# First-layer tile 0 in scaled float16 parts, and new queue orders, in a two-layer graph kernel

## The chip, the cores and the metric

The kernel runs on 8 cores of one Trainium2 chip, one batch element on each core; the cores do not exchange data. The time is the device time of the slowest core, in microseconds (us).

## What is computed

Per batch element x is 1024 x 256 and adj is 1024 x 1024, all float32. The reference, without its helpers:

```
t    = adj @ x;  out = relu(t @ kernel) * mask      # mask: rows of x that are not all zero
x1   = layernorm(x + out)
deg  = sum(adj, axis=-1);  agg = (adj @ x1) / max(deg, 1e-6)
out  = relu(concat([x1, agg]) @ W.T)
result = layernorm(x1 + out)
```

## The kernel before, in words

The 1024 rows are 8 tiles of 128. The products are taken in another order than in the reference: first y = x @ kernel, then adj @ y; and z = x1 @ (second half of W), then adj @ z.

To keep float32 accuracy at float16 speed, a matrix is scaled by a power of two and split in a high and a low float16 part, and a product is the sum of three: high by high, high by low, low by high (high_y_high, high_y_low, low_y_high in the first layer, lines 304 to 334; aggregate1 in the second, line 336; each block of 128 columns k is one instruction each). For an adjacency tile i the split goes through four engines:

- ScalarE, abs_adj(i) (line 550): absolute values with a sum per row, once the tile is loaded;
- TensorE, sum_magnitudes(i) (line 280): one small product that spreads a bound of the tile's size;
- VectorE, set_scale(i) (line 701): the power of two from it;
- GpSimd, adj_high(i) (line 199): the high part; then VectorE, adj_low(i) (line 716): the low part.

BEFORE (line 41) lets each sum_magnitudes wait for the scale ahead of it in SUMS. y is projected in float32 or rounded float32 pieces into four PSUM banks (project_y, project_y_heads, project_y_rests); its scale y_s comes from the sums of abs_x over the four pieces of the transposed x (sum_x, end_sum_x, scale_of_y); y_high (line 566) is made on ScalarE, y_low (line 711) on VectorE.

Tile 0 of the first layer is the exception: aggregate_plain (line 290) multiplies adj tile 0 as it was loaded by a float32 copy of y (keep_y on ScalarE and VectorE), relu_first and add_x_first finish it without scales. Tile 0's own split is made late, for the second layer only: SUMS has column 0 last, and abs_adj(0), adj_high(0) and adj_low(0) stand near the ends of their queues.

After tile i of the first layer: add_x, sums, variance, negate_mean, inverse_root on VectorE, root on ScalarE, norm0 on GpSimd (line 203) give x1; x1_high (ScalarE) and x1_low (VectorE) split it, and a DMA transposes the parts into x1t. Tile 0's transpose is issued by ScalarE (transpose_first, line 604), the others by SyncE in order, after the first has landed (lines 171 to 175). project_uz_high and project_uz_low (lines 377 and 388) form u and z; take_z, z_low, take_u read them out. divide, residual, sums, variance, root, inverse_root and norm1 finish a tile; the last tile's columns go in three parts (divide_part and so on), and four stores write the result.

Each engine runs its list of calls in order; the lists are written out call by call, at the end of each engine's function. The loads are all issued by SyncE at the start: k, four pieces of x transposed, adjacency tiles 0 to 3, W, tile 4, x, tiles 5 to 7 (lines 159 to 168).

Of the kernel before, what the change touches and what calls it, by code (L numbers as in the profile page):

```python
# [4 lines left out]
P = 128  # L5


def graph_layers(nc: bass.Bass, adjt: bass.AP, x: bass.AP, xt: bass.AP, k0: bass.AP, w1: bass.AP, out: bass.AP):
# [8 lines left out]
    F = x.shape[2]  # L17
# [22 lines left out]
    SUMS = [1, 2, 3, T, 4, 5, 6, 7, 0]  # L40
# [5 lines left out]
    with ctx:  # L46
# [27 lines left out]
        y, rel0 = sb("y", [P, T, F + 2]), sb("rel0", [P, F])  # L74
# [12 lines left out]
        kept0 = sb("kept0", [P, 1])  # L87
# [41 lines left out]
        yf_ready = sems("yf_ready", PIECES)  # L129
# [3 lines left out]
        rel0_ready, kept0_ready = sem("rel0_ready"), sem("kept0_ready")  # L133
        up_ready, eps0_first, eps0_ready, xup_ready, inv_w_ready = sem("up_ready"), sem("eps0_first"), sem("eps0_ready"), sem("xup_ready"), sem("inv_w_ready")
        y_done, yh_ready, yl_ready = sem("y_done"), sem("yh_ready"), sem("yl_ready")
        adjh_ready, adjl_ready, wh_ready, wl_ready = sem("adjh_ready"), sem("adjl_ready"), sem("wh_ready"), sem("wl_ready")
        agg0_done, pre0_first, pre0_ready, x1_ready = sem("agg0_done"), sem("pre0_first"), sem("pre0_ready"), sem("x1_ready")
# [45 lines left out]
        def _(pool):  # L183
# [12 lines left out]
            nc.gpsimd.memset(y[:, :, F:F + 2], 1.0).then_inc(consts, 1)  # L196
            nc.gpsimd.memset(col(eps0, 0), LN_EPS / X1_UP ** 2).then_inc(eps0_first, 1)
# [15 lines left out]
            xt_round(1)  # L213
            adj_high(1)
# [3 lines left out]
            adj_high(4)  # L218
            norm0(1)
            adj_high(5)  # L220
# [6 lines left out]
            adj_high(0)  # L227
# [4 lines left out]
        def _(pe):  # L232
# [57 lines left out]
            def aggregate_plain(first, end):  # L290

                if first == 0:
                    pe.wait_ge(adj_loaded[0], 16)
                for k in range(first, end):
                    if k % PER == 0:
                        pe.wait_ge(yf_ready[k // PER], 1)
                    last = nc.tensor.matmul(agg_ps[0][:, 0:F + 1], adj_block(adj_in, 0, k), y[:, k, 0:F + 1], start=(k == 0), stop=(k == T - 1))  # L297
                if end == T:
                    last.then_inc(agg0_done, 1)

            def high_y_high(i, first, end):
                if first == 0:
                    pe.wait_ge(adjh_ready, i)
                    if i == 1:
                        pe.wait_ge(masked_ready, 1)
                        pe.wait_ge(kept0_ready, 1)
                    if i == 2:
                        pe.wait_ge(pre0_first, 1)
                        pe.wait_ge(xup_ready, 1)
                    if i == 3:  # L310
                        pe.wait_ge(rel0_ready, 1)
                        pe.wait_ge(deg_kept_ready, 1)
# [766 lines left out]
```

## Time and profile before

| | |
|---|---|
| time, three runs | 74.99, 75.66, 76.31 us (median 75.66) |
| the profiled execution | 75.64 us |
| its span, slowest core (core 5) | 73.9 us; cores 71.8 to 73.9 |
| busy on core 5 | TensorE 66.5, VectorE 51.3, ScalarE 35.4, GpSimd 17.7 us |
| granted TensorE clock | 0.985 to 1.000 of full |
| DMA | 9.27 MB |

The span goes from the first to the last instruction of a core; the rest of the execution's time lies around it. In the rows PE is TensorE, PEld its weight loads, DVE VectorE, ACT ScalarE, POOL GpSimd, SP SyncE; a q behind a name is the engine's DMA issue. A timeline row gives the start and the duration in us, engine, line, operation, output<-inputs, shapes and count; brackets give the idle time before it and what ended that. Durations of matmuls in the timeline overlap their followers; the chain gives them without the overlap.

### The profile page before, as it was taken

Reading aid. Unit: us, or ns where it says so; the run is one execution under the profiler, and the core shown is the slowest. Engines: PE = TensorE matmul, PEld = TensorE weight load, DVE = VectorE, ACT = ScalarE, POOL = GpSimd, SP = SyncE. Lnnn points to the kernel's source line nnn. Section 1 sums busy time; section 2 is a strip of 40 time slices with the busy share of each in tenths; the row PEclk is TensorE's granted clock in tenths of the full one; section 3 lists DMA queues with packets and bytes.
Section 4 is the critical chain, followed back from the end, with each engine's and each line's share of the span. In section 5 each row is a group of like instructions: output and inputs, shape, how many; then the busy total and the mean of one; then the engine's idle time right before and its main releaser. Section 6 shows DMA issues by size and latency. Waiting matters only on the chain.

```text
span 73.9 us, 1586 instructions; the slowest of 8 cores (71.8 to 73.9 us)
## 1 busy us (share of the span) xinstructions
PE 66.5 (90%) x563; PEld 53.0 (72%) x563; DVE 51.3 (69%) x173; ACT 35.4 (48%) x83; POOL 17.7 (24%) x33
## 2 busy tenths in 40 slices
PE   4999979999999999939999999999999999999500
PEld 3758869888688885815887576758658888889400
DVE  0062245999899987998699799434013999998960
ACT  5264635899897497574905335626033041120110
POOL 5000330062926198179020710330000000000000
PEclk9999999999999999999999999999999999999999
DMA  0799899999999960800113203004200000007312
GB/s 0 244 201 221 233 306 308 324 308 357 328 322 337 318 110 0 80 5 0 35 36 71 60 15 67 0 10 85 56 0 0 0 9 0 0 0 288 142 61 81
DMA packets 7095, 9.27 MB, mean 125 GB/s; under 512 B 4656, under 2 KB 4912, under 8 KB 6960
## 3 DMA queue, kind: packets, MB, share of 16 engines
q1 hardware_dynamic: 6544, 9.05, 43.2%
q10 hardware_dynamic: 544, 0.13, 1.6%
q8 instruction: 4, 0.07, 0.4%
q14 instruction: 3, 0.02, 0.2%
HBM read 7.08 MB, written 1.05 MB: 110 GB/s over the span
## 4 chain that ended last, share of the span: by engine, by line
PE 67%; DMA 16%; DVE 8%; issue 2%; SPq 2%; ACT 1%; DVEq 0%
DMA xt_in<-xt 10%; PE agg_ps L325 7%; PE agg_ps L319 7%; PE agg_ps L331 7%; DMA x1t<-x_parts 6%; PE agg_ps L297 5%; PE uz_ps L385 4%; PE uz_ps L392 4%; PE uz_ps L386 4%; PE agg_ps L353 4%; PE agg_ps L354 4%; PE agg_ps L352 4%; PE sum_ps L354 2%; PE sum_ps L353 2%; PE tr_ps L354 2%
## 5 line engine op out<-in xcount | busy, mean ns | idle before, releaser
L201 POOL TENSOR_SCALAR adj_h<-adj_in,scale 128x1024 f16<-128x1024 f32 x8 | 10.0, 1250 | 8.8 <-DVE scale L703 8.6
L597 ACT ACTIVATE std<-moments,eps 128x1 f32<-128x1 f32 x16 | 4.6, 292 | 14.4 <-DVE moments L746 14.4
L719 DVE SCALAR_TENSOR_TENSOR adj_l<-adj_in,scale,adj_h 128x1024 f16<-128x1024 f32 x8 | 10.1, 1266 | 0.0
L554 ACT ACTIVATE adj_l<-adj_in 128x1025 bf16<-128x1025 f32 x8 | 8.4, 1052 | 1.0 <-DMA adj_in<-adjt 1.0
L206 POOL TENSOR_SCALAR x<-pre,less_mean,rstd 128x256 f32<-128x256 f32 x8 | 5.3, 670 | 14.8 <-DVE less_mean L750 8.8
L331 PE MATMUL agg_ps<-y_h,adj_l 128*128 128x257 f16 x56 | 8.7, 273 | 0.0
L325 PE MATMUL agg_ps<-y_l,adj_h 128*128 128x256 f16 x56 | 8.0, 272 | 0.0
L319 PE MATMUL agg_ps<-y_h,adj_h 128*128 128x257 f16 x56 | 7.9, 273 | 0.0
L783 DVE SCALAR_TENSOR_TENSOR z_l<-uz_ps,z_h 128x256 f16<-128x256 f32 x8 | 3.4, 421 | 5.9 <-ACT z_h L612 5.9
L385 PE MATMUL uz_ps<-w_h,x1t 128*128 128x512 f16 x16 | 6.1, 380 | 1.2 <-DMA x1t<-x_parts 1.2
L353 PE MATMUL agg_ps<-z_l,adj_h 128*128 128x256 f16 x24 | 6.5, 273 | 0.0
L352 PE MATMUL agg_ps<-z_h,adj_h 128*128 128x256 f16 x24 | 6.5, 272 | 0.0
L354 PE MATMUL agg_ps<-z_h,adj_l 128*128 128x256 f16 x24 | 6.5, 272 | 0.0
L612 ACT ACTIVATE z_h<-uz_ps 128x256 f16<-128x256 f32 x8 | 3.1, 381 | 7.0 <-PE uz_ps L392 6.9
L741 DVE BATCH_NORM_STATS2 stats<-pre 128x6 f32<-128x256 f32 x15 | 6.3, 419 | 0.1
L319 PEld LDWEIGHTS agg_ps<-y_h,adj_h 128*128 128x128 f16 x56 | 5.2, 97 | 1.6 <-POOL adj_h L201 0.2
L331 PEld LDWEIGHTS agg_ps<-y_h,adj_l 128*128 128x128 f16 x56 | 5.3, 98 | 1.1
L386 PE MATMUL uz_ps<-w_h,x1t 128*128 128x512 f16 x16 | 6.1, 379 | 0.0
L325 PEld LDWEIGHTS agg_ps<-y_l,adj_h 128*128 128x128 f16 x56 | 5.2, 97 | 0.7
L602 ACT ACTIVATE x_parts<-x 128x256 f16<-128x256 f32 x8 | 3.3, 409 | 4.5 <-POOL x L206 4.5
L779 DVE TENSOR_TENSOR x_parts<-x,x_parts 128x256 f16<-128x256 f32 x8 | 3.8, 481 | 1.6 <-ACT x_parts L602 1.5
L401 PE MATMUL agg_ps<-warm 128*128 128x256 f16 x17 | 3.8, 419 | 1.1 <-DVE warm L877 1.1
(122 smaller groups left out, 159.9 us busy)
## 6 DMA issues: line engine op xcount, KB each, us to landing
adj_in<-adjt SPq DMA_DIRECT2D x8, 512.0 KB, 13.1
xt_in<-xt SPq DMA_DIRECT2D x4, 256.0 KB, 5.4
x_in<-x SPq DMA_DIRECT2D x1, 1024.0 KB, 16.6
w_in<-w SPq DMA_DIRECT2D x1, 512.0 KB, 12.8
out<-res SPq DMA_DIRECT2D x1, 512.0 KB, 3.1
k_in<-k SPq DMA_DIRECT2D x1, 256.0 KB, 3.6
out<-res SPq DMA_DIRECT2D x1, 256.0 KB, 2.4
out<-res SPq DMA_DIRECT2D x2, 128.0 KB, 1.9
```

The source lines that it names most:

```text
L201: nc.gpsimd.tensor_scalar(adj_h[:, i], adj_in[:, i, 0:N], col(scale, i), 1.0, ALU.mult, ALU.mult).then_inc(adjh_ready, 1)
L319: nc.tensor.matmul(agg_ps[i % 3][:, 0:F + 1], adj_block(adj_h, i, k), y_h[:, k, 0:F + 1], start=(k == 0), stop=False)
L325: nc.tensor.matmul(agg_ps[i % 3][:, 0:F], adj_block(adj_h, i, k), y_l[:, k], start=False, stop=False)
L331: last = nc.tensor.matmul(agg_ps[i % 3][:, 0:F + 1], adj_block(adj_l, i, k), y_h[:, k, 0:F + 1], start=False, stop=(k == T - 1))
L352: nc.tensor.matmul(bank[:, 0:F], adj_block(adj_h, i, k), z_h[:, k], start=(k == 0), stop=False)
L353: nc.tensor.matmul(bank[:, 0:F], adj_block(adj_h, i, k), z_l[:, k], start=False, stop=False)
L354: last = nc.tensor.matmul(bank[:, 0:F], adj_block(adj_l, i, k), z_h[:, k], start=False, stop=(k == T - 1))
L385: nc.tensor.matmul(uz_ps[i % 2][:], x1t[:, i, 0, k], w_h[:, k], start=(k == 0), stop=False)
L386: nc.tensor.matmul(uz_ps[i % 2][:], x1t[:, i, 1, k], w_h[:, k], start=False, stop=False)
L554: nc.scalar.activation(adj_l[:, i, 0:N + 1].bitcast(bf16), adj_in[:, i, 0:N + 1], ACT.Abs, accum_out=col(mag, i)).then_inc(mag_ready[i], 1)
L719: nc.vector.scalar_tensor_tensor(adj_l[:, i, 0:N], adj_in[:, i, 0:N], col(scale, i), adj_h[:, i], ALU.mult, ALU.subtract).then_inc(adjl_re ...
L741: nc.vector.bn_stats(stats[:, layer, i], pre1[:, i] if layer else pre0[:, i]).then_inc(stats_ready[layer], 1)
```

## The change

Tile 0 of the first layer is done like the others: its three float16 products replace the float32 product, with scale, eps0, x_up and mask as for tiles 1 to 7. The float32 copy of y is gone; y_high reads PSUM. abs_adj(0), adj_high(0) and adj_low(0) move to the head of their queues; SUMS begins with column 0. Removed are keep_y, relu_first, keep_first_row, add_x_first, one step of degrees and two memsets; added are units(0), epsilon(0) and x_scaled(0). All queue orders but SyncE's are new. The functions:

```diff
-    SUMS = [1, 2, 3, T, 4, 5, 6, 7, 0]
+    SUMS = [0, 1, 2, 3, T, 4, 5, 6, 7]
...
 
-            def aggregate_plain(first, end):
-
-                if first == 0:
-                    pe.wait_ge(adj_loaded[0], 16)
-                for k in range(first, end):
-                    if k % PER == 0:
-                        pe.wait_ge(yf_ready[k // PER], 1)
-                    last = nc.tensor.matmul(agg_ps[0][:, 0:F + 1], adj_block(adj_in, 0, k), y[:, k, 0:F + 1], start=(k == 0), stop=(k == T - 1))
-                if end == T:
-                    last.then_inc(agg0_done, 1)
-
...
             def high_y_high(i, first, end):
                 if first == 0:
-                    pe.wait_ge(adjh_ready, i)
+                    pe.wait_ge(adjh_ready, i + 1)
                     if i == 1:
                         pe.wait_ge(masked_ready, 1)
-                        pe.wait_ge(kept0_ready, 1)
                     if i == 2:
-                        pe.wait_ge(pre0_first, 1)
-                        pe.wait_ge(xup_ready, 1)
-                    if i == 3:
-                        pe.wait_ge(rel0_ready, 1)
-                        pe.wait_ge(deg_kept_ready, 1)
-                    if i > 3:
-                        pe.wait_ge(pre0_ready, i - 3)
+                        pe.wait_ge(xup_ready, PER)
+                    if i > 2:
+                        pe.wait_ge(pre0_ready, i - 2)
                         pe.wait_ge(deg_kept_ready, i - 2)
                 for k in range(first, end):
-                    if i == 1 and k % PER == 0:
+                    if i < 2 and k % PER == 0:
                         pe.wait_ge(yh_ready, k // PER + 1)
                     nc.tensor.matmul(agg_ps[i % 3][:, 0:F + 1], adj_block(adj_h, i, k), y_h[:, k, 0:F + 1], start=(k == 0), stop=False)
...
                 if first == 0:
-                    pe.wait_ge(adjl_ready, i if i else T)
+                    pe.wait_ge(adjl_ready, i + 1)
                     if i == 0:
-                        pe.wait_ge(scale_ready[0], 1)
+                        pe.wait_ge(scale_ready[SUMS[-1]], 1)
                     elif i < 3:
                         pe.wait_ge(yl_ready, 2 + i)
                     elif i < LATE:
...
 
-            def keep_y(p):
-                act.wait_ge(y_done, p + 1)
-                nc.scalar.activation(y[:, pair(p), 0:F], y_pair(p), ACT.Copy).then_inc(yf_ready[p], 1)
-
             def y_high(p):
                 if p == 0:
                     act.wait_ge(ys_ready, 1)
-                act.wait_ge(yf_ready[p], 1)
-                nc.scalar.activation(y_h[:, pair(p), 0:F], y[:, pair(p), 0:F], ACT.Copy, scale=y_s[:]).then_inc(yh_ready, 1)
-
-            def relu_first():
-                act.wait_ge(kept0_ready, 1)
-                act.wait_ge(agg0_done, 1)
-                nc.scalar.activation(rel0[:], agg_ps[0][:, 0:F], ACT.Relu, scale=kept0[:]).then_inc(rel0_ready, 1)
+                act.wait_ge(y_done, p + 1)
+                nc.scalar.activation(y_h[:, pair(p), 0:F], y_pair(p), ACT.Copy, scale=y_s[:]).then_inc(yh_ready, 1)
 
             def x_scaled(i):
 
-                act.wait_ge(up_ready, i)
-                if i == 1:
-                    act.wait_ge(xtr_done, 2)
+                act.wait_ge(up_ready, i + 1)
+                if i < PER:
+                    act.wait_ge(xtr_done, i + 1)
                 else:
                     act.wait_ge(x_loaded, 16)
-                source = x_ps[:, 1] if i == 1 else x_in[:, i]
+                source = x_ps[:, i] if i < PER else x_in[:, i]
                 nc.scalar.activation(x_up[:, i], source, ACT.Copy, scale=col(up, i)).then_inc(xup_ready, 1)
...
-                if i == 1:
+                if i == 0:
                     dve.wait_ge(masked_ready, 1)
                 dve.wait_ge(agg0_done, i + 1)
-                dve.wait_ge(xup_ready, i)
+                dve.wait_ge(xup_ready, i + 1)
                 nc.vector.scalar_tensor_tensor(pre0[:, i], agg_ps[i % 3][:, 0:F], col(masked, i), x_up[:, i], ALU.max, ALU.add).then_inc(pre0_ready, 1)
```

GpSimd's queue:

```diff
             xt_round(1)
+            adj_high(0)
             adj_high(1)
             adj_high(2)
             adj_high(3)
             norm0(0)
             adj_high(4)
+            adj_high(5)
             norm0(1)
-            adj_high(5)
             adj_high(6)
             adj_high(7)
             norm0(2)
             norm0(3)
             norm0(4)
             norm0(5)
-            adj_high(0)
             norm0(6)
             norm0(7)
```

The new order of TensorE, after the warm-up, to the projection of tile 4 (behind it come the rest of the second layer's blocks, tile 5 ending with blocks 6 and 7 two blocks into tile 6, then the last tile's parts as before):

```
project_y(0,0); project_y(0,1); project_y(1,0); project_y_heads(2,0); project_y_rests(2,0); sum_x(0); 
sum_x(1); sum_x(2); sum_x(3); end_sum_x(); project_y(1,1); project_y_heads(2,1); sum_magnitudes(0); 
sum_rows(0); project_y_rests(2,1); project_y_heads(3,0); project_y_rests(3,0); project_y_heads(3,1); 
transpose_x(0); project_y_rests(3,1); transpose_x(1); sum_magnitudes(1); sum_rows(1); high_y_high(0,0,2); 
sum_rows(2); high_y_high(0,2,6); sum_rows(3); sum_rows(4); sum_rows(5); sum_rows(6); sum_rows(7); 
high_y_high(0,6,8); high_y_low(0,0,6); sum_magnitudes(2); high_y_high(1,0,4); high_y_low(0,6,8); 
low_y_high(0,0,2); high_y_high(1,4,8); high_y_low(1,0,4); low_y_high(0,2,4); sum_magnitudes(3); 
high_y_low(1,4,6); low_y_high(0,4,8); high_y_low(1,6,8); high_y_high(2,0,2); sum_magnitudes(T); 
high_y_high(2,2,6); low_y_high(1,0,2); high_y_high(2,6,8); low_y_high(1,2,4); high_y_low(2,0,4); 
low_y_high(1,4,6); high_y_low(2,4,6); low_y_high(1,6,8); high_y_low(2,6,8); high_y_high(3,0,2); 
sum_magnitudes(4); high_y_high(3,2,8); low_y_high(2,0,2); high_y_low(3,0,4); low_y_high(2,2,6); 
high_y_low(3,4,6); low_y_high(2,6,8); high_y_low(3,6,8); high_y_high(4,0,8); high_y_low(4,0,4); 
sum_magnitudes(5); low_y_high(3,0,2); high_y_low(4,4,8); low_y_high(3,2,6); low_y_high(4,0,2); 
low_y_high(3,6,8); low_y_high(4,2,6); high_y_high(5,0,4); sum_magnitudes(6); project_uz_high(0); 
sum_magnitudes(7); low_y_high(4,6,8); high_y_high(5,4,8); project_uz_low(0); high_y_low(5,0,2); 
high_y_high(6,0,4); high_y_low(5,2,6); high_y_high(6,4,8); high_y_high(7,0,4); high_y_low(5,6,8); 
high_y_low(6,0,8); high_y_high(7,4,6); aggregate1(0,0,1); low_y_high(5,0,4); project_uz_high(1); 
low_y_high(5,4,8); project_uz_low(1); high_y_high(7,6,8); low_y_high(6,0,6); aggregate1(2,0,1); 
low_y_high(6,6,8); aggregate1(3,0,1); high_y_low(7,0,4); aggregate1(2,1,2); high_y_low(7,4,8); 
aggregate1(1,0,1); project_uz_high(2); low_y_high(7,0,2); project_uz_low(2); low_y_high(7,2,6); 
aggregate1(0,1,2); aggregate1(4,0,1); aggregate1(1,1,2); aggregate1(3,1,2); low_y_high(7,6,8); 
project_uz_high(3); project_uz_low(3); project_uz_high(4)
```

The new order of ScalarE, to take_u(1):

```
abs_x(0); round_k(); abs_x(1); abs_x(2); abs_x(3); abs_adj(0); y_high(0); y_high(1); abs_adj(1); y_high(2); 
y_high(3); abs_adj(2); x_scaled(0); abs_adj(3); x_scaled(1); abs_w(); root(0,0); abs_adj(4); w_high(); 
x1_high(0); x_scaled(2); root(0,1); x_scaled(3); abs_adj(5); transpose_first(); abs_adj(6); abs_adj(7); 
x_scaled(4); x1_high(1); take_z(0); root(0,2); root(0,3); take_u(0); x1_high(2); x_scaled(5); take_z(1); 
take_u(1)
```

The new order of VectorE, to add_x(4); before, adj_low(3) stood ahead of negate_mean(0,1), adj_low(4) behind inverse_root(0,1), and w_low behind add_x(4):

```
top_of_k(); spread_top(); rest_of_k(); xt_split(0); xt_split(1); scale_of_y(); set_scale(0); y_low(0); 
y_low(1); adj_low(0); set_scale(1); units(0); y_low(2); mask_rows(); units(1); y_low(3); set_scale(2); 
units(2); adj_low(1); epsilon(0); set_scale(3); add_x(0); sums(0,0); variance(0,0); keep_degree(0); 
adj_low(2); units(3); inverse_root(0,0); set_scale(OF_W); negate_mean(0,0); add_x(1); set_scale(4); 
epsilon(1); units(4); sums(0,1); keep_degree(1); degrees(0); epsilon(2); variance(0,1); x1_low(0); adj_low(3); 
adj_low(4); epsilon(3); negate_mean(0,1); set_scale(5); inverse_root(0,1); keep_degree(2); add_x(2); 
sums(0,2); w_low(); units(5); set_scale(6); keep_degree(3); set_scale(7); variance(0,2); add_x(3); x1_low(1); 
sums(0,3); negate_mean(0,2); keep_degree(4); add_x(4)
```

## Rows read from the trace of the kernel before

**Rows 1.** The page: busy us, share of the span and instructions of each engine.

```profile
PE 66.5 (90%) x563; PEld 53.0 (72%) x563; DVE 51.3 (69%) x173; ACT 35.4 (48%) x83; POOL 17.7 (24%) x33
```

**Rows 2.** The list of cores: span and mean granted clock.

```profile
core 4: 73.1 us, clock 1.000
...
core 5: 73.9 us, clock 1.000
```

**Rows 3.** Who waited for whom, core 5: total us, times, longest.

```profile
PE uz_ps L385 <- DMA x1t<-x_parts: 1.2, 1, 1.2
...
PEld agg_ps L319 <- POOL adj_h L201: 0.2, 1, 0.2
```

**Rows 4.** Timeline of core 5 at the transposes; DMA issues (count, us to landing).

```profile
23.77 1.31 ACTq L607 DMA_TRANSPOSE x1t<-x_parts  x1
...
25.19 1.06 ACT L554 ACTIVATE adj_l<-adj_in 128x1025 bf16<-128x1025 f32 x1 [1.01 <-DMA adj_in<-adjt]
...
28.36 0.10 PEld L385 LDWEIGHTS uz_ps<-w_h,x1t 128*128 128x128 f16 x1 [0.24 <-DMA x1t<-x_parts]
...
x1t<-x_parts ACTq DMA_TRANSPOSE x1, 4.5
...
x1t<-x_parts SPq DMA_TRANSPOSE x1, 4.2
...
x1t<-x_parts SPq DMA_TRANSPOSE x7, 2.4
```

**Rows 5.** Timeline of VectorE, core 5, at the end.

```profile
66.72 0.48 DVE L821 SCALAR_TENSOR_TENSOR pre<-sum_ps,rdeg,u 128x256 f32<-128x256 f32 x1 [0.18 <-PE sum_ps L354]
```

**Rows 6.** The chain that ended last, core 5: start us, us, what.

```profile
13.60 0.98 PE agg_ps L297 x4
...
14.68 2.71 PE agg_ps L297 x12
...
18.75 0.46 PE agg_ps L325 x4
...
22.74 0.66 PE agg_ps L325 x6
```

**Rows 7.** Timeline of ScalarE, core 5, from 9.8 to 14.5 us.

```profile
9.84 0.63 ACT L548 ACTIVATE xt_abs<-xt_in 128x512 bf16<-128x512 f32 x1 [0.91 <-DMA xt_in<-xt]
...
11.94 1.34 ACT L570 ACTIVATE y_h<-y,y_s 128x512 f16<-128x512 f32 x2 [1.38 <-DVE y_s L862]
...
13.26 1.06 ACT L554 ACTIVATE adj_l<-adj_in 128x1025 bf16<-128x1025 f32 x1
...
14.23 0.19 ACT L554 ACTIVATION_READ_ACCUMULATOR adj_l<-adj_in 128x1 bf16 x1
```

**Rows 8.** Adjacency tile 0: its issue, and issue to landing on cores 5 and 0.

```profile
3.06 2.62 SPq L157 DMA_DIRECT2D adj_in<-adjt  x4
...
adj_in<-adjt SPq DMA_DIRECT2D x1, 512.0 KB, 8.1
...
adj_in<-adjt SPq DMA_DIRECT2D x1, 512.0 KB, 7.0
```

**Rows 9.** Timeline of VectorE and GpSimd, core 5, from 12.6 to 15.1 us.

```profile
12.69 0.75 DVE L713 SCALAR_TENSOR_TENSOR y_l<-uz_ps,y_s,y_h 128x512 f16<-128x512 f32 x1 [0.79 <-ACT y_h L570]
...
14.73 0.16 DVE L703 TENSOR_SCALAR scale<-sum_ps 128x1 uint32<-128x1 uint32 x1
...
14.99 1.11 POOL L201 TENSOR_SCALAR adj_h<-adj_in,scale 128x1024 f16<-128x1024 f32 x1 [4.48 <-DVE scale L703]
```

**Rows 10.** Timeline of GpSimd and VectorE, core 5, where their instructions meet.

```profile
21.75 0.55 POOL L206 TENSOR_SCALAR x<-pre,less_mean,rstd 128x256 f32<-128x256 f32 x1 [1.58 <-DVE rstd L765]
...
25.60 1.51 POOL L206 TENSOR_SCALAR x<-pre,less_mean,rstd 128x256 f32<-128x256 f32 x1 [2.13 <-DVE rstd L765]
...
31.71 1.28 DVE L719 SCALAR_TENSOR_TENSOR adj_l<-adj_in,scale,adj_h 128x1024 f16<-128x1024 f32 x1
...
31.89 2.08 POOL L201 TENSOR_SCALAR adj_h<-adj_in,scale 128x1024 f16<-128x1024 f32 x1 [2.04 <-DVE scale L703]
```

## Prediction before the run

> **What bounds the kernel now.** I read the profile from the page to the single instruction. The first part of the page has TensorE busy 66.5 of 73.9 us [rows 1]; the list of cores has core 5 as the slowest, 73.9, and core 4 next, 73.1 [rows 2]. So the end is set by when TensorE's stream of products starts, how long it is, and what holes it has. The list of who waited shows few holes on core 5: 1.2 us for the transposed x1 of tile 1 and 0.2 for the high part of an adjacency tile [rows 3]; a weight load waits 0.24 more for the transposed x1 of tile 0 [rows 4]. From the first product of tile 0, about 13.5 [rows 6], there is nothing else. Before that TensorE follows the loads. After the last full tile VectorE finishes the output [rows 5]; its list there keeps its length. The profiled execution took 75.64 us, 1.74 more than its span; the median of the runs is 75.66, the same within 0.02.
>
> **What the change removes.** Tile 0 of the first layer is 8 float32 products, in the trace 16 records at 2.71/12 = 0.226 us, 3.6 us [rows 6]. The new form is 24 float16 products at 0.66/6 = 0.11, 2.6 us [rows 6]. TensorE's stream gets 1.0 us shorter. The four copies of y, relu_first, keep_first_row, a step of degrees and two memsets go; units(0), epsilon(0) and x_scaled(0) come. These lie beside TensorE's stream, on engines that wait for loads or products there, and I cost the exchange at nothing of its own. abs_adj(0), adj_high(0) and adj_low(0) are not new work: before runs them late for the second layer; it is their new place that costs. Reading y from PSUM instead of its copy leaves y_high at the 0.67 us each of its rows (1.34 for two) [rows 7]; bounds half a tenth either way, hidden below the chain that follows.
>
> **What it adds: a chain ahead of tile 0.** Before, tile 0 needed adjacency tile 0 and y as they were. Now it needs a magnitude (ScalarE), a column product (TensorE), a scale (VectorE) and a rounding (GpSimd). I walk the new queues on core 5.
> ScalarE: the last xt piece is read from 9.84, until 10.5 [rows 7]. Adjacency tile 0 is issued at 3.06 and lands 8.1 later, 11.16 [rows 8]. So abs_adj(0) runs 11.2 to 12.3 (1.05; its accumulator read ends 1.16 after the start, as 14.23 + 0.19 does against 13.26) [rows 7]. Behind it wait y_high(0) and (1), to 13.6, abs_adj(1), to 14.7 and its column at 14.8, y_high(2) and (3), to 16.0, then abs_adj(2), column at 17.2. Before, y_high(0) and (1) began at 11.94; the new instruction fills ScalarE's idle time only in part and moves all of its list by 0.35, and abs_adj(2) stays put.
> TensorE: sum_magnitudes(0) stands in the middle of the y products and holds them until 12.5. The rest of these (14 of 256 columns at 0.11 [rows 6], two float32 transposes) take until 14.8, and sum_magnitudes(1), put ahead of tile 0, releases at 14.9. Tile 0 so starts at 14.95, 1.4 later than in the trace [rows 6], with six row sums inside it.
> VectorE and GpSimd: scale 0 at 12.7; GpSimd follows a scale by 0.26 and rounds a tile in 1.11 [rows 9], so tile 0 from 13.0 to 14.1. VectorE does y_low(0), y_low(1) (0.7 each [rows 9]) and adj_low(0), 14.35 to 15.5, and only then set_scale(1); so adjacency tile 1 is rounded 15.75 to 16.9. y_low(2) is ready at 16.5, y_low(3) at 17.35.
> On TensorE this gives: 14 of the 24 products of tile 0 between 14.95 and 16.9, with 0.1 to 0.2 of waiting for y; sum_magnitudes(2) at 17.2; from there 26 products in sequence, 2.85, to 20.1. At that point tile 0 and the first two thirds of tile 1 are done. In the trace the same was done at 18.75 + 0.46 = 19.2 [rows 6]. **The start costs 0.9, with the 1.0 saved already in it.** Bounds: with all the chain hidden -1.0; with adjacency tile 0 landing a microsecond later still, +1.9.
>
> **What the new orders give back.** The three waits of before: 0.2 + 0.24 + 1.16 = 1.6 on core 5. Tile 1 of x1 is now called for behind 25 more products (of tiles 5 to 7), 2.7 us later: by my walk at 35.3. VectorE finishes x1_low(1) about 32; the slow landing of the trace, 4.2 after issue, would be up to 0.9 late, the usual 2.4 is in time [rows 4]. So I take the 1.16 as gone (bounds: 0.3 to 1.16 regained).
>
> **What the new orders cost later.** I carried the walk on to the end.
> (a) GpSimd and VectorE hinder each other where both read SBUF: adj_high(7) of before, from 31.89, took 2.08 instead of 1.11, next to VectorE's adj_low from 31.71; norm0(1) from 25.60 took 1.51 instead of 0.55, next to adj_low(4) [rows 9, 10]. A collision costs up to the rest of the other engine's instruction, some 0.97. In the new lists tile 1 is done on TensorE at 22.7; add_x(1), set_scale(4) follow, and GpSimd has norm0(0) (0.55) until 23.5 and adj_high(4) until 24.6. That holds x1_low(0), whose x1_high is ready at 24.3, by 0.25; behind it adj_low(3) and adj_low(4) run back to back until 27.4 ahead of set_scale(5), so scale 5 comes at 27.6, adj_high(5) ends at 28.9, and TensorE, there at 28.75 (78 products of 0.11 from 20.1), waits 0.25. Behind add_x(2) and sums(0, 2) w_low (as long as adj_low, about 1.2) stands ready at 28.65, is held by adj_high(5), and ends at 30.1; norm0(1) and, with scale 6 at 30.4, adj_high(6) follow, to 31.8, and the column of tile 7 waits for scale 6: together 0.15.
> (b) The first transpose is issued by ScalarE behind abs_adj(5), at 26.3 instead of 23.77, as abs_adj(5) itself waits for its load until 25.19 [rows 4]. In the trace it took 4.5 beside the running loads and landed at 28.3; transposes without loads take 2.4 [rows 4]. From 26.3 I take it to land at 28.8 to 29.6, as the loads end at about 28; TensorE wants it at 29.45: 0.1. Bounds 0 to 1.35 (26.3 + 4.5 = 30.8).
> (c) u of tile 2 comes 0.07 late for the projection of tile 4.
> From there the second layer has the same products, no wait that I find, and the same last step: divide(6) of before starts right behind its tile, at 66.72 [rows 5]; in the new list adj tile 5 ends two blocks of three products closer to tile 6, and VectorE's seven instructions between the two divides, 2.0 us, just fit the 1.96.
> Sum on core 5: +0.9 - 1.6 + 0.25 + 0.15 + 0.1 + 0.07 = -0.1, span 73.8. Core 4 had none of the 1.16 and started 0.3 later before: 73.1 + 0.9 - 0.3 - 0.4 + 0.6 = 73.9, the same. With 1.74 around it: **75.5 us, no change.**
>
> The Trainium skill, "SBUF — State Buffer", section "SBUF: two separate sides", says that VectorE and GpSimd share a port pair under an exclusive lock, taken for a whole instruction, by whichever starts first, when VectorE's has two SBUF inputs. The 2.08 agrees with it; by this rule the later instruction always loses everything that is left of the other, which is the second rival below at its full price, and at (a) my sum would stay as it is.
>
> **Rivals.**
> 1. *The chain hides.* Adjacency tile 0 lands after 7.0 on core 0 [rows 8]; if it does so everywhere, abs_adj(0) fits ahead of y_high(0) and the start costs 1.0 less; with none of the late waits core 5 ends at 73.9 - 1.0 + 0.9 - 1.6 = 72.2 and core 4 beside it, time 73.9. Against: cores decide by the slowest, the magnitude can't begin before 10.5, and adj_low(0) stands ahead of set_scale(1) either way. 0.14.
> 2. *GpSimd and VectorE collide in a row* (slower). From 28.6 to 33 the new lists put w_low, x1_low(1), norm0(1), adj_high(6) and adj_high(7) next to each other. If x1_low(1) or w_low loses to two GpSimd instructions in turn, add_x(4) and scale 6 come 1 us late each and tiles 6 and 7 wait for both: +1.9, time 77.4. It decides as soon as more than 1.6 of such waiting reaches TensorE. For: 0.97 was paid twice in the trace [rows 10]. Against: TensorE has products of tiles 4 and 5 queued ahead, which cover the first microsecond. 0.18.
> 3. *The late transpose.* It lands at 30.8: +1.25, time 76.75. 0.13.
> 4. *The forecast*, 75.5, its own range 74.6 to 76.3: 0.55.
> Reading the change as doing less than it says has no ground: the float32 products are gone from the text of the kernel.
>
> **Numbers.** A measurement of this kernel tells about 2% from no change (its runs span 74.99 to 76.31); 2% is 1.5 us. Faster by over 2% is rival 1, 0.14; slower by over 2% is rival 2, 0.18; the rest, 0.68, within. The range leaves out about half of rivals 1 and 2: 74.0 to 77.1.
>
> **What would show it.** Right: on the slowest core the first float16 product of tile 0 near 15.0; abs_adj(0) right at the landing, near 11.2; adj_high(1) near 15.8; no wait for x1 of tile 1; the projection of tile 4 near 45.7 as before (45.5). Wrong: tile 0 starting before 14, or 2 us of waits on TensorE between 28 and 35, or a last divide not right behind tile 6.

## The result, and the profile after

The changed kernel takes 76.91 us (median of four runs, 76.81 to 77.31) against 75.98 for the kernel before beside it: ratio 1.0227, 95% interval 1.0166 to 1.0288. It is slower by some 2% where no change was forecast. Here and below the medians are of all executions, while the ratios leave out those in which the cores of one die ran longer at a lower granted clock, or which took over 1.5% more than the fastest of their kernel (here 76.31 and 77.97 of the kernel before), so the two need not agree. The profiled execution took 76.99.

The list of cores of the changed kernel, then the busy line of its page [rows 2, 1]:

```profile
core 0: 72.8 us, clock 0.982
core 1: 73.1 us, clock 0.987
core 2: 73.0 us, clock 1.000
core 3: 74.7 us, clock 0.997
core 4: 75.2 us, clock 0.989
core 5: 73.4 us, clock 0.993
core 6: 73.1 us, clock 0.989
core 7: 72.9 us, clock 1.000
```

```profile
PE 66.0 (88%) x571; PEld 52.2 (69%) x571; DVE 50.7 (67%) x170; ACT 34.9 (46%) x82; POOL 16.8 (22%) x31
```

TensorE is busy 0.5 us less on the slowest core than on that of before (66.0 for 66.5), and yet two cores stand 1.3 us or more above the rest. The other six lie at 72.8 to 73.4. So there are two questions: why six cores are no faster than before, and what holds cores 3 and 4. The list of who waited for whom bears on the second, core 4 [rows 3] (total us, times, longest):

```profile
PE uz_ps L363 <- DMA x1t<-x_parts: 1.7, 1, 1.7
...
PE sum_ps L279 <- ACT adj_l L546: 0.4, 1, 0.4
```

TensorE's timeline of core 4 places both waits (start us, us; the bracket is idle time and its releaser). The rows answer to [rows 6] and, for the projections, to the 1.16 of [rows 3]:

```profile
12.65 0.18 PE L279 MATMUL sum_ps<-mag,down 128*128 128x1 bf16 x1 [0.36 <-ACT adj_l L546]
...
15.06 0.38 PE L297 MATMUL agg_ps<-y_h,adj_h 128*128 128x257 f16 x2
...
35.38 0.38 PE L363 MATMUL uz_ps<-w_h,x1t 128*128 128x512 f16 x1
...
48.03 0.59 PE L370 MATMUL uz_ps<-w_l,x1t 128*128 128x512 f16 x2
50.33 0.39 PE L363 MATMUL uz_ps<-w_h,x1t 128*128 128x512 f16 x1 [1.71 <-DMA x1t<-x_parts]
```

The start stands where the prediction put it for core 5 (15.06 for 14.95; the projection of tile 1 at 35.38 for 35.3, without a wait). The new wait is at the projection of tile 5, 50.33. The timelines of ScalarE, GpSimd and VectorE of core 4 [rows 7, 9, 5] show the chain ahead of tile 0 (the first four rows), then how tile 5 of x1 is made (41.97 to 44.97), and the last divide:

```profile
11.44 1.06 ACT L546 ACTIVATE adj_l<-adj_in 128x1025 bf16<-128x1025 f32 x1 [0.85 <-DMA adj_in<-adjt]
...
15.97 1.12 POOL L195 TENSOR_SCALAR adj_h<-adj_in,scale 128x1024 f16<-128x1024 f32 x1 [1.73 <-DVE scale L683]
17.66 1.12 POOL L195 TENSOR_SCALAR adj_h<-adj_in,scale 128x1024 f16<-128x1024 f32 x1 [0.57 <-DVE scale L683]
...
17.80 2.05 DVE L694 SCALAR_TENSOR_TENSOR adj_l<-adj_in,scale,adj_h 128x1024 f16<-128x1024 f32 x1
...
41.97 0.43 DVE L750 TENSOR_TENSOR x_parts<-x,x_parts 128x256 f16<-128x256 f32 x1 [1.08 <-ACT x_parts L583]
42.31 0.18 DVE L719 BATCH_NORM_AGGREGATE moments<-stats 128x2 f32<-128x6 f32 x1
...
44.97 0.41 DVE L750 TENSOR_TENSOR x_parts<-x,x_parts 128x256 f16<-128x256 f32 x1
...
67.94 0.48 DVE L780 SCALAR_TENSOR_TENSOR pre<-sum_ps,rdeg,u 128x256 f32<-128x256 f32 x1
```

The row at 44.97 is x1_low(5); its transpose is issued at 45.4. TensorE is there for it at 48.03 + 0.59 = 48.62. So the new order leaves 3.2 us from issue to use. (variance(0, 5), 42.31, stands in VectorE's list behind x1_low(4), which had waited 1.08 for ScalarE; its own input was ready at 37.9, so the tile lost time there. No run tests that step.) A transpose without company takes 2.4 here, which fits in the 3.2. The DMA view of short windows shows the one of tile 5 on core 4 (45.3 to 46.6), what came into its packets (47 to 47.5), and the transpose of tile 3 (40.5 to 41) to compare with, as [rows 4] did:

```profile
x1t<-x_parts SPq DMA_TRANSPOSE x1, 4.9
...
q8 instruction: 1, 0.02, 26.1%
...
x1t<-x_parts SPq DMA_TRANSPOSE x1, 2.4
```

Queue q8 carries instructions; run 8 shows that they are TensorE's. The one packet took 26.1% of 16 engines over 0.5 us, 2.1 us of one engine. The transpose, whose packets are spread over the engines, landed after 4.9; that its packets on that one engine stood behind the instruction packet is a reading; the part on the prediction has a row for it, from the kernel before. On the eight cores tile 5 landed after 3.1, 3.2, 2.7, 4.8, 4.9, 3.5, 3.1 and 2.9, every other tile from 2 to 7 after 2.4 to 2.7. Waits for it: 1.66, 1.71 and 0.28 on cores 3, 4 and 5, none elsewhere; each is the landing less 3.2, within 0.05.

### The profile page after: what moved, and what is told of

Read it like the earlier page. It is cut to its first block, busy times and chain, and to the rows that moved or that the text cites. A ratio compares the mean times of both kernels' runs of the same rounds, so it can differ in the third digit from the quotient of the medians.

```text
span 75.2 us, 1591 instructions; the slowest of 8 cores (72.8 to 75.2 us)
## 1 busy us (share of the span) xinstructions
PE 66.0 (88%) x571; PEld 52.2 (69%) x571; DVE 50.7 (67%) x170; ACT 34.9 (46%) x82; POOL 16.8 (22%) x31
## 4 chain that ended last, share of the span: by engine, by line
PE 60%; DMA 18%; DVE 12%; issue 3%; SPq 3%; ACT 1%; DVEq 0%; ACTq 0%
DMA adj_in<-adjt 11%; PE agg_ps L297 10%; PE agg_ps L309 10%; PE agg_ps L303 9%; DMA x1t<-x_parts 6%; PE uz_ps L363 4%; PE uz_ps L370 3%; PE uz_ps L364 3%; PE agg_ps L332 3%; PE agg_ps L330 3%; PE agg_ps L331 3%; SPq L150 2%; PE tr_ps L330 2%; PE tr_ps L332 2%; PE tr_ps L331 2%
## 5 line engine op out<-in xcount | busy, mean ns | idle before, releaser
L195 POOL TENSOR_SCALAR adj_h<-adj_in,scale 128x1024 f16<-128x1024 f32 x8 | 9.1, 1139 | 9.2 <-DVE scale L683 9.2
L694 DVE SCALAR_TENSOR_TENSOR adj_l<-adj_in,scale,adj_h 128x1024 f16<-128x1024 f32 x8 | 10.9, 1368 | 0.0
L309 PE MATMUL agg_ps<-y_h,adj_l 128*128 128x257 f16 x64 | 10.4, 273 | 0.0
L303 PE MATMUL agg_ps<-y_l,adj_h 128*128 128x256 f16 x64 | 9.9, 272 | 0.0
L297 PE MATMUL agg_ps<-y_h,adj_h 128*128 128x257 f16 x64 | 9.5, 273 | 0.0
L309 PEld LDWEIGHTS agg_ps<-y_h,adj_l 128*128 128x128 f16 x64 | 6.1, 97 | 1.4
L303 PEld LDWEIGHTS agg_ps<-y_l,adj_h 128*128 128x128 f16 x64 | 6.0, 97 | 1.2
L297 PEld LDWEIGHTS agg_ps<-y_h,adj_h 128*128 128x128 f16 x64 | 5.7, 97 | 1.1 <-POOL adj_h L195 0.2
L232 PE MATMUL uz_ps<-k_in,xt_in 128*128 128x256 f32 x16 | 4.4, 411 | 0.9 <-DMA xt_in<-xt 0.9
```

The source lines that it names most:

```text
L195: nc.gpsimd.tensor_scalar(adj_h[:, i], adj_in[:, i, 0:N], col(scale, i), 1.0, ALU.mult, ALU.mult).then_inc(adjh_ready, 1)
L297: nc.tensor.matmul(agg_ps[i % 3][:, 0:F + 1], adj_block(adj_h, i, k), y_h[:, k, 0:F + 1], start=(k == 0), stop=False)
L303: nc.tensor.matmul(agg_ps[i % 3][:, 0:F], adj_block(adj_h, i, k), y_l[:, k], start=False, stop=False)
L309: last = nc.tensor.matmul(agg_ps[i % 3][:, 0:F + 1], adj_block(adj_l, i, k), y_h[:, k, 0:F + 1], start=False, stop=(k == T - 1))
L694: nc.vector.scalar_tensor_tensor(adj_l[:, i, 0:N], adj_in[:, i, 0:N], col(scale, i), adj_h[:, i], ALU.mult, ALU.subtract).then_inc(adjl_re ...
```

## The experiments

Runs 1 to 4, 5 to 8, 9 and 10, and 11 and 12 share a chip each.

**1. The instruction packet moved.** In TensorE's queue behind each warm-up product:

```
+                for _ in range(6):
+                    pe.wait_ge(warm_ready, 1)
```

> Edit: the changed kernel with 102 satisfied waits in TensorE's queue, six behind each of the 17 warm-up products, where TensorE has no other work; nothing else. By the trace of the changed kernel a 16 KB packet of the queue named instruction comes each time TensorE has gone through some 250 instructions (at 20 to 21, 28 to 32, 45 to 47 and 58 to 61 us). Theory A (the instruction packet in the midst of the transpose of x1 of tile 5 makes it land after 4.9 instead of 2.5 us): TensorE goes through about 17.5 instructions per us here (256 in 14.6 us), so the third packet comes some 5.8 us earlier, at 39 to 41.4, between the transposes of tiles 2 and 3; x1t of tile 5 lands after 2.4 to 2.6 on every core, the wait of 1.71 at the projection of tile 5 goes, the slowest core is near 73.5 and the time near 75.3. Theory B (the transpose is slow because of what else runs at 46 us, whatever the packets do): x1t of tile 5 still lands after 4 to 5 us on some cores, time 76.9. Theory C (the packet is the cause but the start is 0.9 dearer than before as well): time 75.3 to 75.9, still above the kernel before on the same chip where that has no wait.

76.72 us, 1.0115 (1.0065 to 1.0165). The third packet came at 39.9 to 42.1, tile 5 landed without delay on all cores and had no wait. But the waits weren't free. The row of the warm-ups, core 0:

```profile
1.06 5.85 PE L379 MATMUL agg_ps<-warm 128*128 128x256 f16 x17 [1.06 <-DVE warm L834]
```

They took 5.85 in place of 3.81. If the waits set the pace there, that is 5.85/102 = 57 ns for each; it is 20 ns if they come on top of the products, and run 8 speaks for the first. Tile 0 started at 15.3 to 16.6, 1.4 later on the mean of the cores, which took most of the gain: the time is above the 75.3 to 75.9 expected.

**2. Half as many** (`range(3)`).

> Edit: the same with 51 waits (three behind each warm-up product). Theory A: the third instruction packet comes some 2.9 us earlier, at 42 to 44.3, on the transpose of tile 4 (its packets run from 42.7 to 44.5) or at the end of that of tile 3; then the late transpose is that of tile 4, landing after 3 to 5 us on some cores, the wait moves to the projection of tile 4 (now started at 45.20 without a wait) and is 0.5 to 2 us, tile 5 lands after 2.5, time 76 to 77. Theory B: the late one stays tile 5 at 46 us, and tile 4 has no wait.

1.0259 (1.0131 to 1.0387). This expectation missed: the third packet did not come earlier (45.3 to 48.3), and tile 5 stayed the late one. The DMA view of core 4 (46.9 to 47.4, then 45.2 to 45.8) has the case of the changed kernel over again, with a wait of 1.83:

```profile
q8 instruction: 1, 0.02, 27.1%
...
x1t<-x_parts SPq DMA_TRANSPOSE x1, 5.0
```

So the packet's time is not simply the count of instructions ahead of it over a rate.

**3. The use moved.** In TensorE's order of the changed kernel:

```
+            aggregate1(2, 3, 4)
+            aggregate1(1, 3, 4)
+            aggregate1(3, 3, 4)
             project_uz_high(5)
-            aggregate1(2, 3, 4)
             aggregate1(0, 4, 5)
-            aggregate1(1, 3, 4)
             project_uz_low(5)
-            aggregate1(3, 3, 4)
```

> Edit: in TensorE's order three blocks of the second layer (nine products, 0.11 each, 1.0 us) are moved ahead of the projection of tile 5; nothing else. Theory A (the order leaves the projection of tile 5 no slack for a transpose that takes over 2.5): the wait of 1.71 on the slowest core falls to 0.7, the slowest core comes down by about 1.0 to 74.2, time 75.9; the late landing itself stays, 4 to 5 us on some cores. If instead the rest of the kernel is short somewhere behind it (the transposes of tiles 6 and 7 queue behind that of tile 5), the wait reappears at the projection of tile 6 and the time stays at 76.9.

75.86 us, 1.0016 (0.9966 to 1.0066): the loss is gone, and the time is the one expected, in part by luck, as follows. Core 0, DMA view (45.3 to 46.2) and TensorE's timeline:

```profile
q8 instruction: 1, 0.02, 8.9%
...
x1t<-x_parts SPq DMA_TRANSPOSE x1, 3.5
```

```profile
47.88 0.59 PE L370 MATMUL uz_ps<-w_l,x1t 128*128 128x512 f16 x2
...
49.30 0.38 PE L363 MATMUL uz_ps<-w_h,x1t 128*128 128x512 f16 x1
```

A landing of 3.5 that cost 0.28 in the changed kernel costs nothing here. The landings of 4 to 5 that the expectation left standing didn't occur: 2.7 to 3.5 on the eight cores. Over all six kernels with this order (runs 3, 5, 6, 9, 11 and 12; 48 cores) tile 5 never took more than 3.9, and never a wait; in the three with the changed kernel's order around it and the packet near it (the changed kernel, runs 2 and 7) it took 4.7 to 5.4 on 7 of 24. So moving the nine products gave slack (about 4.0 on core 0, so that a landing of 4.9 would still have cost 0.9, an estimate from these rows), and the bad meetings with the packet went as well. How the loss divides between the two these runs don't tell.

**4. The kernel before with 34 waits** (`range(2)`).

> Edit: the kernel before with 34 satisfied waits in TensorE's queue, two behind each warm-up product; nothing else. Theory A (chance of where the instruction packets fall decides part of the difference between the two kernels): the third packet, 44.4 to 48.0 before, comes 1.9 us earlier, 42.5 to 46, on the transpose of tile 5 (packets 43 to 45.2); x1t of tile 5 then lands after 3.5 to 5 us on some cores, which have about 2.5 us of slack in this kernel, so TensorE waits 0 to 1 us there; on core 5 the second packet (30.0) comes at about 28, ahead of the transpose of tile 1 (from 30.1), and its wait of 1.16 goes. Time between 74.8 and 76.5. Theory B: no transpose moves, and the time is that of the kernel before.

1.0044 (0.9982 to 1.0107), the time of the kernel before. Core 5's wait for tile 1 went, but two other cores waited 0.44 and 0.88 for theirs. On core 2 the third packet fell on tile 5; DMA view (42.3 to 43.3) and TensorE's timeline there:

```profile
q8 instruction: 1, 0.02, 9.8%
...
x1t<-x_parts SPq DMA_TRANSPOSE x1, 3.6
```

```profile
46.41 0.38 PE L385 MATMUL uz_ps<-w_h,x1t 128*128 128x512 f16 x1
```

x1_low(5) had ended at 42.1, 4.3 before that product: the old order holds 4.3 where the new one holds 3.2, and TensorE did not wait.

**5. The column product of tile 0 later**, on top of the order of run 3:

```
-            sum_magnitudes(0)
-            sum_rows(0)
             project_y_rests(2, 1)
             project_y_heads(3, 0)
+            sum_magnitudes(0)
+            sum_rows(0)
             project_y_rests(3, 0)
```

> Edit: the order of the run e3_uz5_later (projection of tile 5 nine products later), and in TensorE's queue the column product sum_magnitudes(0) with sum_rows(0) moved behind six float32 products of y (project_y_rests(2,1) and project_y_heads(3,0), about 0.9 us). Theory A (what is left of the loss is the start: in e3 TensorE stood still for 0.4 to 0.9 us, on one core 1.8, at sum_magnitudes(0) while adjacency tile 0 landed, with y products queued behind it): the wait shrinks by about 0.6 on most cores, the first float16 product of tile 0 comes at 14.1 to 14.4 in place of 14.4 to 14.95, and spans come down by 0.5: time near 75.3, ratio to the kernel before 0.99 to 1.0. Rival D (the chain magnitude, scale, rounding is what tile 0 waits for, so that the hole only moves to the first product of tile 0): tile 0 starts as in e3, time 75.9.

1.007 (1.0018 to 1.0123), no gain, where 0.99 to 1.0 was expected. The hole at that column closed on most cores, and one of 0.4 opened at the next, sum_magnitudes(1), ahead of tile 0 (14.1 to 15.2; 16.15 on core 6, whose granted clock was 0.959). ScalarE's list sets the pace there, neither of the two theories quite.

**6. No magnitude for tile 0.** sum_magnitudes(0), abs_adj(0) and set_scale(0) are left out; run 3's order otherwise:

```
+            nc.gpsimd.memset(col(scale, 0), 8.0).then_inc(scale_ready[0], 1)
...
+                if i == 0:
+                    pool.wait_ge(adj_loaded[0], 16)
```

> Edit: the order of e3_uz5_later, and adjacency tile 0 gets the fixed scale 8 from a memset; its magnitude (ScalarE), column product (TensorE) and scale (VectorE) are left out, and its rounding on GpSimd waits for the load alone. It prices the chain ahead of tile 0. Theory A (the chain costs the 1.4 later start that both traces show): ScalarE gets to y_high(0) and (1) 1.1 earlier, TensorE has no hole at sum_magnitudes(0), tile 0 starts 0.6 to 1.1 earlier, at 13.6 to 14.1, spans 72.0 to 72.6, time near 75.0. Rival D (the later start comes from y and its rounding, the new places of the float32 products and transposes): tile 0 starts less than 0.3 earlier and the time stays at 75.6 to 75.9.

75.42 us, 1.0004 (0.9951 to 1.0058). Tile 0 starts at 13.7 to 14.5, core 4:

```profile
13.75 0.38 PE L300 MATMUL agg_ps<-y_h,adj_h 128*128 128x257 f16 x2
```

The median core of its executions takes 72.7, that of run 5 on the same chip 73.2, that of the kernel before 72.8. So the magnitude of tile 0 with its column product and scale costs some 0.5 us a core, at the low end of what the expectation gave it, and without it the kernel is level with the one before. (Run 5 differs from run 6 also in where that column product stands.)

**7. The changed kernel once more.**

> Edit: none, the changed kernel once more, beside the others on the same chip. Both theories: 76.9, 1.0 above e3_uz5_later; on one to four cores x1t of tile 5 lands after 4 to 5 us and TensorE waits 0.3 to 1.8 for it, and those cores are the slowest. If its time is 76 or less, then the difference between it and e3 was the chip's and not the order's.

Median 77.09 of its six executions, beside 75.78 for the kernel before and 75.76 for run 5; one of the six took 75.34. In the profiled execution (79.2) tile 5 landed after 4.8 or 5.4 on cores 0, 2 and 7. Core 2, its slowest, had a granted clock of 0.961; the list of waits is that of core 7, at 0.990:

```profile
PE uz_ps L363 <- DMA x1t<-x_parts: 2.3, 1, 2.3
```

On core 3 of the same execution the packet came later, at 48.9. There tile 5 landed after 2.4, without a wait, and tile 6, which the packet met, took 3.8; core 6 has the same with 48.5 and 3.5. This is the changed kernel with no instruction added. Core 3, DMA view (48.8 to 49.2, 47.9 to 48.2 and 45.3 to 45.6):

```profile
q8 instruction: 1, 0.02, 18.2%
...
x1t<-x_parts SPq DMA_TRANSPOSE x1, 3.8
...
x1t<-x_parts SPq DMA_TRANSPOSE x1, 2.4
```

**8. The packet moved again, in idle places.** The changed kernel with 18 waits ahead of the warm-ups, three behind each, four behind each product of project_y.

> Edit: the changed kernel with 101 satisfied waits in TensorE's queue, as many as in e1_fetch_early, but placed where that run and e2_fetch_mid showed room: 18 ahead of the first warm-up, three behind each warm-up product, four behind each of the eight float32 products of project_y (0.48 us each). Theory A: tile 0 starts as in the changed kernel (14.0 to 15.1; e1 lost 1.2 there, at 57 ns a wait); the third instruction packet of TensorE's queue comes at 39 to 41.5; x1t of tile 5 lands after 2.4 to 2.6 on all cores and the wait at its projection is gone; spans 72.6 to 73.6, time 75.3 to 75.7, about 1.3 under the changed kernel. Theory B: the wait for x1t of tile 5 stays at 1 us or more on some core, time 76.9.

75.81 us, 1.0111 (1.0031 to 1.019) of the kernel before; 1.3 below run 7 by the medians. Core 4's DMA view, all of the span, then 40 to 40.6 and 45 to 45.6:

```profile
q8 instruction: 5, 0.08, 0.5%
q14 instruction: 3, 0.02, 0.3%
...
q8 instruction: 1, 0.02, 10.2%
...
x1t<-x_parts SPq DMA_TRANSPOSE x1, 2.4
```

More instructions for TensorE make a fifth packet on q8 (four before) and none on q14: q8 is TensorE's. With its packet at 40.0 to 41.4, tile 5 lands after 2.4 on every core and no core waits for it, in the changed kernel's own order of products. On three cores tile 3 took 2.6 or 2.7 in its place. The second packet now came at 25.5 to 26.5, on the first transpose. On core 0 this landed after 5.1, and four cores waited for it, 0.24 to 0.87; core 0:

```profile
PE uz_ps L365 <- DMA x1t<-x_parts: 0.9, 1, 0.9
```

These waits can account for the 0.1 by which the time stays above the range expected; no run takes them away. The 17 waits added ahead of the warm-ups (one stood there already) moved the start of these from 1.06 to 2.00, 55 ns for each.

**9 to 12. Looking for a version below both.** Run 9 also moves sum_magnitudes(1) behind the first two products of tile 0:

> Edit: the order of the run e5_magnitude_later, and sum_magnitudes(1) moved behind the first two products of tile 0 and the row sums of tiles 1 and 2 (some 0.35 us of TensorE's work). In e5 the hole of 0.4 moved from the column of tile 0 to that of tile 1, which stood ahead of tile 0. Theory A (a core's span is the start of tile 0 plus 58.4, so every tenth at the start counts): the first product of tile 0 comes at 13.7 to 14.4, 0.4 earlier than in e5, what is left of the hole is under 0.2, undisturbed cores take 72.4 to 73.2, time 75.2 to 75.4. Rival D (the loads and ScalarE's list of y_high and abs_adj set the pace up to 17 us): tile 0 starts earlier, but the hole reappears at y_l or at sum_magnitudes(2), and spans stay at 73.2, time 75.6.

75.31 us, 1.0048 (1.0015 to 1.0082). Tile 0 starts at 13.3 to 14.5, and the hole comes back later, core 5:

```profile
16.35 0.39 PE L303 MATMUL agg_ps<-y_l,adj_h 128*128 128x256 f16 x2 [0.34 <-DVE y_l L688]
```

The time lies in the range of theory A, but the hole at y_l came back on three of the eight cores (0.28 to 0.34), as rival D had it, and there is no gain on the kernel before. Run 10 gives the kernel before the remedy of run 3, at tile 1:

```
-            project_uz_high(1)
-            project_uz_low(1)
             low_y_high(5, 0, 4)
             aggregate1(2, 0, 1)
             low_y_high(5, 4, 8)
+            project_uz_high(1)
+            project_uz_low(1)
```

> Edit: the kernel before with the projection of tile 1 moved behind eight products of tile 5 and three of the second layer (11 products, 1.2 us) in TensorE's order; nothing else. The kernel before also has a transpose in the way of an instruction packet (x1t of tile 1, packets from 29.4 to 32.5, packets of TensorE's instructions from 28 to 32.8), and waits up to 1.16 for it. Theory A: the wait at the projection of tile 1 goes on all cores, cores that took 73.9 to 74.5 for it come down to 72.2 to 73.2, undisturbed cores keep a median of 72.7, the time is 74.7 to 75.2, below the kernel before on the same chip by about 0.6 in the median of its runs; that is the size by which the changed kernel's start is dearer. Rival: the later z of tile 1 or the later first bank holds something else, and the time stays at 75.4 or rises.

1.0097 (1.0058 to 1.0136), slower: the products put ahead weren't ready themselves. Core 4, and the same 0.96 on all eight:

```profile
32.24 0.62 PE L331 MATMUL agg_ps<-y_h,adj_l 128*128 128x257 f16 x4 [0.96 <-DVE adj_l L719]
```

Run 11 moves y_low(0) ahead of set_scale(0) on VectorE, on top of run 9; run 12 also moves y_high(0) ahead of abs_adj(0) on ScalarE.

> Edit: the order of e9_two_magnitudes_later, and on VectorE y_low(0) moved ahead of set_scale(0). In e9 VectorE stood still for 1.6 to 2.0 us before set_scale(0) while y_high(0) was done at 11.5 to 11.9, and TensorE then waited 0.28 to 0.34 for y_l near 16 on three cores; a core's span was the start of tile 0 plus 58.8 to 59.2 in place of 58.4. Theory A (the lists of VectorE and ScalarE, with the magnitude put in their head, set the pace to 17 us): y_low(1) to y_low(3) come 0.6 earlier, the waits for y_l go, undisturbed cores take 0.3 less than in e9, time level with the kernel before or 0.3 above it. Rival: adj_low(0) and set_scale(1) in between keep the list where it was, and the time stays 0.4 above the kernel before.

> Edit: as e11_ylow_first, and on ScalarE y_high(0) moved ahead of abs_adj(0), into the idle 0.4 to 1.0 us in which ScalarE waits for adjacency tile 0. Theory A: y_high(0) is done at 11.0 to 11.7 where adjacency lands late, ScalarE's list from y_high(1) on moves 0.3 to 0.6 earlier on those cores and stays put on the others; spans 0 to 0.3 below e11; time level with the kernel before, ratio 0.995 to 1.003. Rival: the scale of tile 0 now comes 0.3 to 0.7 later and tile 0 waits for its rounding on GpSimd: spans 0.3 above e11.

1.0125 (1.0025 to 1.0225) and 1.0082 (1.0033 to 1.0131); both are slower than was expected of them. In run 11 the scale of tile 0 got late instead, and tile 0 waited for its rounding, by 0.53 to 0.83 on all eight cores; core 4:

```profile
14.48 0.28 PE L297 MATMUL agg_ps<-y_h,adj_h 128*128 128x257 f16 x1 [0.79 <-POOL adj_h L195]
```

On core 6 of it an instruction packet fell on tile 4, which landed after 4.3, for a wait of 1.36. In run 12 the rounding was in time; waits of 0.2 to 0.8 for the magnitude of tile 0 and of 0.2 for y_l stayed. No version here is below the kernel before.

## Why the prediction was wrong

**TensorE's stream, -1.0: right within 0.1.** From the first product of tile 0 to the end a core without waits takes 58.4 (core 0: 14.36 to 72.8); before it took 59.3 (core 7: 12.95 to 72.2).

**The start, +0.9 net: right in kind, somewhat too dear.** The chain runs as it was walked, on core 4 within 0.25: abs_adj(0) at the landing, adjacency tile 1 rounded at 15.97 for 15.75. Which core has the late load changes from execution to execution: core 5 was this time at 14.22. On the five cores that wait for no transpose (0, 1, 2, 6, 7) the first product of tile 0 comes 1.4 later on the mean (14.42 for 12.99), as was walked, and their spans are 73.0 on the mean for 72.4 in the list of cores of the kernel before: +0.6. Run 6 puts some 0.5 on the magnitude with its column product and scale. Against rival 1, the chain did not hide: six of the eight cores wait 0.3 to 0.9 at that column product.

**Three waits given back, 1.6 on core 5: right for most of it.** The 1.16 and the 0.24 are gone. The third is not: a weight load still waits 0.17 for the high part of an adjacency tile, core 5:

```profile
PEld agg_ps L297 <- POOL adj_h L195: 0.2, 1, 0.2
```

The 0.2 and the 0.24 were waits of weight loads, beside which the products themselves show no idle time of 0.1 or more, so what they gave back to the span may have been less. Core 5 went from 73.9 to 73.4 with 0.28 of a new wait in it.

**The later costs (a) to (c), 0.57: not paid.** Between 20 and 45 no product on any core waits 0.12 or more, though weight loads wait up to 0.3 there. Collisions there are: norm0(1), 28.75, took 1.51 for 0.55, and ahead of that stretch adj_low(1), 17.80, took 2.05 for 1.28, next to GpSimd's adj_high(2), which ran from 17.66 to 18.78. The Trainium skill, "SBUF — State Buffer", section "SBUF: two separate sides", says that VectorE, with two SBUF inputs, and GpSimd share a port pair under an exclusive lock, which the one that starts first holds for its whole instruction. By that rule the row would be 18.78 + 1.28 - 17.80 = 2.26, an estimate, and the trace agrees within 0.2. But the products of TensorE did not wait for these collisions; so rival 2 did not come about either.

**"From there the second layer has the same products, no wait that I find": this step failed.** The walk went by TensorE's products; for the transposes after the first two it writes down no landing at all, which takes each to be in time. Tile 5 has 3.2 from issue to use, and its transpose takes up to 5.4 when an instruction packet falls into it; 1.66 and 1.71 on two cores are the whole distance from 73.0 to 74.7 and from 73.5 to 75.2, and since the slowest of eight cores counts, two are enough. A slow landing was on the table: [rows 4] has 4.2, which the prediction used as a bound for tile 1, and 4.5, on which rival 3 rests for tile 0 (26.3 + 4.5 = 30.8). Rival 3 so had the right kind of wait at the wrong tile; that its time, 76.75, is near the 76.91 is luck, and so is it that 76.91 lies in the stated 74.0 to 77.1. The 4.2 was used without its cause being asked for. The DMA view of the kernel before, core 5, 29.8 to 30.2, has it beside the slow transpose of tile 1 (25.6% of 16 engines over 0.4 us, 1.6 us of one engine):

```profile
q8 instruction: 1, 0.02, 25.6%
...
x1t<-x_parts SPq DMA_TRANSPOSE x1, 4.2
```

This instruction packet ended at 31.64. In the same view, first from 29 to 33.5 and then from 31.64 to 33.5, 43 of the transpose's 544 packets start after it; a sixteenth, one engine's share, would be 34:

```profile
q1 hardware_dynamic: 544, 0.13, 35.1%
...
q1 hardware_dynamic: 43, 0.01, 4.2%
```

Runs 1, 7 and 8 show the cause: the same order of products with the packet elsewhere has no wait at tile 5 (all cores of runs 1 and 8, cores 3 and 6 of run 7), and with the packet near it tile 5 lands after up to 5.4. Run 3 shows an order that has more slack there and does not lose the time.

**The last step: right.** divide(6) at 67.94 follows its tile's last product, 67.55 + 0.27.

The sum for core 5 was 73.8 and it took 73.4; for core 4 73.9, and without the wait it would have been 73.5. So without the new wait the sum would have been 0.4 too high on core 4, and 0.7 on core 5 with its 0.28 taken off, as the later costs were not paid and the start was somewhat cheaper; what made it miss is the one wait of 1.7 that it lacks.

What stays open: what sets the moment of a packet; the runs do not tell. 102 more instructions moved it by 5, 51 by nothing, and after reordering nine products its late times did not come again. Nor do they tell why it differs between the cores of one execution.

## What to carry to other kernels

For each transfer in the middle of a kernel write down the time from its issue to its use, and hold it against the slowest landing of its kind in the trace, not the usual one: a slack of 3.2 was safe by the median (2.4) and lost 1.7 by the tail (4.9). A reordering that gains on every engine can spend such slack without any row of its engines showing it. And with eight cores of which the slowest counts, a late landing that some cores meet (7 of 24) is paid nearly every time: of the ten executions of the changed kernel one took less than 76.8.

## What was unexpected of the hardware

Instruction packets take part in the DMA traffic. Four of 16 KB (0.07 MB) a core come in an execution on TensorE's queue, each takes 0.9 to 2.5 us of one DMA engine, and a transpose that it meets lands after up to 5.4 in place of 2.4. The Trainium skill, "Runtime: NRT & Kernel Launch", section "Instruction fetch mechanics", says that an engine fetches its instructions in 16 KiB blocks over a DMA queue of its own, and that the crossing of a block is mostly hidden. The traces agree on the blocks, and TensorE itself is not seen to stop at one; here the cost was another transfer's. And a wait that is already satisfied is not free on TensorE's queue: 57 ns each in run 1, if the six behind each product of 0.22 set the pace there (5.85/102), and 55 ns each in run 8, where 17 stood ahead of the warm-ups; three behind each product were hidden in run 2 (3.81, as without them).
